# Eight early gathers a tile in place of eleven, and no wait between gathers behind the streaming

**Trace summary.** One profiled execution on the slowest core, in us unless ns is written; L12 is line 12 of the kernel. 1 busy time (PEld: TensorE's weight loads), 2 busy tenths in 40 slices (PEclk: granted clock), 3 DMA queues, 4 the chain that ended last, 5 costly groups with the idle time before them and its releaser, 6 DMA issues.

```text
span 1617.5 us, 24712 instructions; the slowest of 8 cores (1565.5 to 1617.5 us)
## 1 busy us (share of the span) xinstructions
PE 874.6 (54%) x8521; PEld 546.7 (34%) x8521; DVE 998.6 (62%) x3178; ACT 166.0 (10%) x711; POOL 753.1 (47%) x786
## 2 busy tenths in 40 slices
PE   7899888899998968796886766500000000000000
PEld 6455555556655635464454444300000000000000
DVE  5499898888888876554865535652323253056565
ACT  4465110010110100010000000100000000000000
POOL 4464200000000155531555555555774645787773
PEclk9999999999999979998997988855555555555555
DMA  8998999999999989898998887314121111211121
GB/s 266 287 329 296 282 322 318 324 313 323 323 327 323 324 269 311 290 335 286 309 292 245 276 237 230 116 39 145 49 67 32 43 30 36 67 46 43 42 52 33
DMA packets 88467, 334.72 MB, mean 207 GB/s; under 512 B 18271, under 2 KB 43222, under 8 KB 55054
## 3 DMA queue, kind: packets, MB, share of 16 engines
q1 hardware_dynamic: 41246, 274.60, 50.6%
q0 software_dynamic: 21488, 40.18, 10.7%
q10 hardware_dynamic: 25600, 18.28, 4.2%
HBM read 316.53 MB, written 19.81 MB: 208 GB/s over the span
## 4 chain that ended last, share of the span: by engine, by line
issue 27%; DMA 25%; DVE 23%; DVEq 11%; POOL 10%; PE 1%; POOLq 1%; ACTq 1%; PEld 0%; ACT 0%; SPq 0%; PEldq 0%
DMA adj_sb<-tab,own_list 8%; POOL adj_sb L515 8%; DMA adj_sb<-tab,adj_sb 7%; DVE col L902 4%; DVE best L926 3%; DMA adj_sb<-ctab_early 2%; DVE top L900 2%; DMA adj_sb<-tab,part_list 2%; DVE code_sb L904 2%; DMA adj_sb<-tab,own_lane_list 2%; DVEq L930 2%; DMA adj_sb<-in_adj 2%; DVEq L907 1%; DMA ctab_early<-rows,idx 1%; DVEq L901 1%
## 5 line engine op out<-in xcount | busy, mean ns | idle before, releaser
L652 PE MATMUL sum_ps<-hparts,adj_sb 128*128 128x384 bf16 x4096 | 831.5, 333 | 82.6 <-DMA adj_sb<-in_adj 47.2
L653 PE MATMUL code_ps<-w,adj_sb 128*128 128x8 bf16 x4096 | 710.1, 173 | 5.2 <-issue 5.1
L652 PEld LDWEIGHTS sum_ps<-hparts,adj_sb 128*128 128x128 bf16 x4096 | 409.2, 100 | 387.9 <-issue 103.5
L653 PEld LDWEIGHTS code_ps<-w,adj_sb 128*128 128x128 bf16 x4096 | 397.0, 97 | 7.1 <-issue 6.8
L515 POOL DMA_INDIRECT adj_sb<-tab,adj_sb x184 | 186.0, 1011 | 137.9 <-DMA adj_sb<-tab,adj_sb 73.4
L490 POOL DMA_INDIRECT ctab_early<-rows,idx x39 | 38.8, 996 | 381.6 <-DVE idx L1007 379.5
L584 POOL DMA_INDIRECT adj_sb<-tab,own_list x118 | 142.2, 1205 | 38.0 <-DMA adj_sb<-tab,own_list 31.8
L698 PE MATMUL turn_ps<-lanes_sum,to_row 128*16 128x129 f32 x2 | 0.6, 410 | 219.9 <-DVEq L1225 219.9
L515 POOL DMA_INDIRECT adj_sb<-tab,part_list x79 | 80.0, 1012 | 58.3 <-issue 34.4
L532 POOL TENSOR_TENSOR adj_sb<-adj_sb 128x2048 f32<-128x2048 f32 (+1 forms) x18 | 74.2, 4146 | 57.6 <-DMA adj_sb<-in_adj 57.6
L900 DVE MAX8 top<-code_sb 128x8 f32<-128x512 f32 x138 | 95.6, 693 | 8.7 <-issue 1.8
(11 more groups left out here) (196 smaller groups left out, 1144.0 us busy)
## 6 DMA issues: line engine op xcount, KB each, us to landing
adj_sb<-in_adj SPq DMA_DIRECT2D x256, 1024.0 KB
tab<-zero ACTq DMA_DIRECT2D x8, 528.0 KB
adj_sb<-in_xT SPq DMA_DIRECT2D x4, 1024.0 KB, 10.9
tab<-out_sb ACTq DMA_DIRECT2D x64, 64.0 KB
rows<-in_x ACTq DMA_DIRECT2D x63, 64.0 KB
adj_sb<-tab,adj_sb POOLq DMA_INDIRECT x203
adj_sb<-ctab_early ACTq DMA_DIRECT2D x1, 2050.0 KB, 37.1
adj_sb<-tab,own_list POOLq DMA_INDIRECT x118
```

Source lines behind the costliest of these rows:

```text
L652: pe.matmul(sum_ps[b][:, 0:HW], a, hparts[:, jb * HW:(jb + 1) * HW], start=jb == 0, stop=False)
L653: mm = pe.matmul(code_ps[b][:, jb:WORDS:TILES], a, w8[:], start=jb == 0, stop=jb == TILES - 1, skip_group_check=True)
```

**Timings so far.**

| what | before |
|---|---|
| time, median of 3 runs | 1620.98 us (1608.71, 1620.98, 1702.86) |
| profiled execution: time, span | 1619.28 us, 1617.5 us |
| PE, DVE, ACT, POOL busy | 54%, 62%, 10%, 47% of the span |
| chain that ended last: issue, DMA, DVE, DVEq, POOL | 27%, 25%, 23%, 11%, 10% |
| list table loaded back (`adj_sb<-ctab_early`), issue to landing | 37.1 us |
| last early gather of the chain, from, to | 1132.62 us, 1135.36 us |
| POOL busy, 1000 to 1040 and 1040 to 1080 us | 23.40 us, 23.58 us |
| PE busy, 1000 to 1040 and 1040 to 1080 us | 30.02 us, 3.20 us |

**Computes.**

```
# layer 0
h   = x @ weight
out = relu(adj @ h + bias)
pool[i] = max over j with adj[i, j] != 0 of out[j]
x = layernorm(x + pool)
# layer 1
cos = beta * (x @ x.T) / (|x| |x|.T + 1e-7)
P   = softmax(cos where adj is set)
x = layernorm(x + P @ x)
```

**Patch.** PACE goes from 11 to 8. The late gathers and the gathers of layer 1 lose `one_by_one()`, the wait for the gather in front, and with it the count of `issued` that it needs. The early gathers keep it.

```
-    PACE = 11
+    PACE = 8
...
                 for s, ids in enumerate(columns):
-                    one_by_one()
                     pool.indirect_dma_start(out=got_late[b][:, s * F:(s + 1) * F], out_offset=None, in_=tab0,
-                                            in_offset=bass.IndirectOffsetOnAxis(ap=ids, axis=0),
-                                            engine_sem=issued).then_inc(got0[b], 16)
+                                            in_offset=bass.IndirectOffsetOnAxis(ap=ids, axis=0)).then_inc(got0[b], 16)
...
                 for s, ids in enumerate(columns):
-                    one_by_one()
                     pool.indirect_dma_start(out=got[b][:, s * TW:(s + 1) * TW], out_offset=None, in_=tab1,
-                                            in_offset=bass.IndirectOffsetOnAxis(ap=ids, axis=0),
-                                            engine_sem=issued).then_inc(got1[b], 16)
+                                            in_offset=bass.IndirectOffsetOnAxis(ap=ids, axis=0)).then_inc(got1[b], 16)
```

**After the run.** The kernel now needs 1.3% more time.

The change makes the kernel slower: 1634.03 us median against 1613.2 us, 20 executions of each; the ratio is 1.0132 with a 95% interval of 1.0095 to 1.0169. The profiled execution of after has a span of 1622.0 us on core 1. In some executions of every kernel the cores of one die end later at a lower granted clock: ratios and the table leave these out, and the profiled execution of before is one of them (clock 0.774 on cores 0 to 3 against 0.789, core 1 at 1617.5 us where its median is 1609), so a stage of it is compared here, and not its end.

The account below looks back on a forecast made before the run. GpSimd was taken to bound the kernel from the middle of the streaming to the last early gather. 1621 us less 15 (early gathers) and 7 (waits behind the streaming) gave about 1599 us, range 1576 to 1622.

Parts of the forecast that it names:

- the engine that bounds everything behind the streaming: Behind the streaming: GpSimd's idle time lost by dropping the waits counted as gain, 5 to 8 us on the path.
- 15 us: Early gathers with PACE 8: they end 15 us sooner, from about 20 us at tile 39 less some 5 us.
- the floor that the stream sets: Streaming up to tile 39: the stream allows 16.2 us a tile, though GpSimd would need 15.4 us.
- 5 us off for waits between tiles: Second set of early gathers: GpSimd waiting for the stream between tiles loses some 5 us.
- the 55 gathers behind tile 60: Early gathers that no longer fit in the second set move behind tile 60, at the same 1.77 us each.
- the streaming ends much sooner: End of the streaming: much sooner than before, while the early gathers end only 15 us sooner.
- The free wait: Gathers behind the streaming: the wait is nearly free, idle 0.32 us against 0.25; dropping it gains 5 to 8 us.
- the mean of 1.2 us of an own gather: Layer 1 gathers for the core's own rows: their long mean of 1.2 us stays.
- strongest way to the slow side: Second set waits out the stream at 16.2 us a tile, unwaited gathers crowd the queue: 1630 us; slower 0.07.

**Why the prediction was wrong.**

The forecast was 1599 us, in a range of 1576 to 1622, and the kernel took 1634. It started from 1621 us, the median of three executions; over 20 before takes 1613. So it foresaw a gain of 22 us, and 21 us were lost. Two steps failed, and the size of a third was too small.

**The main cause was not in the forecast.** It took GpSimd for the engine that bounds everything behind the streaming, and let every microsecond of idle time that it loses count as gain. That holds on one die only. On the other, which sets the time, VectorE falls into stretches in which each small instruction or drain takes about 0.73 us in place of 0.12, while GpSimd issues gathers. With the change cores 1 and 3 have such a stretch of 27 us, in place of 4.4 us, in the normalisation behind the fourth of the own tiles of layer 1 (128 rows each); VectorE ends last there, 32 us behind the last gather in place of 20. With the waits alone taken away, at the old pace, these two cores ended at 1620 and 1621 us where they had ended at 1609 and 1603, while the other die gained 19 to 25 us. With the pace alone changed, and every wait kept, the profiled execution has no stretch there, and these two cores ended at 1614 and 1615. With PACE 8 and the waits missing in layer 1 alone the two odd cores of the slower die ended at 1628 and 1630 us (before 1615 and 1608 on that chip). When GpSimd was made to stop in the midst of a stretch, VectorE was back to its old step 5 to 7 us later, and the normalisation took 12.6 us where the eight that weren't interrupted took 20.6 to 28.2. So a stretch needs the gathers to go on; that is shown. What starts it is open. The missing wait makes it come, but isn't needed for it: with PACE 8 and the waits missing in layer 0 alone, it showed in layer 1 on cores 2 and 3 of the one execution traced, with each gather there waiting, and 7 of 15 executions of before had one core some 20 us late. Nor do the gathers alone hold it: on core 1 of before VectorE was slow from 1483.7 to 1488.3 us and had its old step at 1542, with gathers all the way. Taking 20 small instructions out of the stretch gave back 6 us or so. Nor is it shown why in layer 1 it was nearly always the odd cores of one die. One difference stands in the trace: the odd cores issue a gather every 1.22 us, the even ones every 1.26. But the odd cores of the faster die do so too, without a stretch, and core 2, an even one, had it once.

The stretch isn't a lock on the shared ports. The Trainium skill, on its page "SBUF — State Buffer" (Who interferes with whom), says that a VectorE instruction with two inputs in SBUF contends with a GpSimd instruction that reads SBUF. The trace agrees with that rule for something else. These are a multiplication of VectorE and the gather that starts beside it, on core 1 of before:

```profile
1534.71 2.03 DVE L1219 TENSOR_TENSOR hparts<-adj_sb,weights 128x1792 f32<-128x1792 f32 x1
...
1534.92 2.64 POOL L584 DMA_INDIRECT adj_sb<-tab,own_list  x1 [0.27 <-DMA adj_sb<-tab,own_list]
```

The gather takes 2.64 us in place of 0.95. All 16 long ones among the 118 overlap such a multiplication, and this is why the mean own gather costs 1.2 us. In the stretch the gathers stay at 0.95 us and VectorE's instructions at 0.17; it is the drains between them that grow, and they stay long for 5 us and more with GpSimd at rest.

**The same slowness took the gain of layer 0.** The first run of late gathers, those of layer 0 behind the streaming, ended 16 us sooner on core 1 (1274 against 1290 us), but the scatters behind them wait for VectorE's normalisation, and began at 1297 in place of 1300 us; their wait went from 20.3 to 40.4 us. (With the pace alone changed the gathers ended at 1276, so most of these 16 us aren't owed to the missing waits. On core 0, where before had less of the slowness, it was 1265 against 1275 us, and 1288 against 1291 for the scatters.) On core 5, where VectorE isn't slow, the scatters began at 1261 in place of 1272 us.

**The pace brought no 15 us, it cost about 9.** The forecast had the scatter of tile 39 some 20 us sooner, since it took 16.2 us a tile as the floor that the stream sets, and let the second set of early gathers follow at the same distance; then it took 5 us off for waits between tiles. The scatter came even 36 us sooner, with 15.2 us a tile: at this place the stream set no floor. But the distance isn't fixed. The load of the class list, which must be there before the second set, took 58.8 us in place of 37.1, and VectorE waited 46.74 us for it with the work that GpSimd's next scatter needs. The second set started 6 us sooner on core 1 and up to 6 us later on others, and lost about 4 us in itself, near the forecast's 5. With the pace alone changed, every core ended 5 to 12 us later. That the 55 gathers behind tile 60 cost much what they cost before them was right: they stand 1.80 us apart, forecast 1.77. The 278 early gathers end at 1123 to 1134 us before and at 1129 to 1137 us after. That the streaming ends much sooner (995 us in place of 1042 on core 1) and nothing follows from it was right too. Why the load slowed was not tried; it ran while GpSimd still gathered, up to 711 us, which it didn't before.

**The free wait was not so free.** The forecast took 0.07 us a gather, 5 to 8 us in all on the path. Where nothing else is in the way, on the faster die, the kernel with the waits alone taken away gained 19 to 25 us. On core 5, in the kernel with both parts, the late gathers span 13 us less and the gathers of layer 1 11 us less. The mean hid it: most gathers lose nothing (0.27 us idle with and without the wait), but 27 of the 117 late ones idled 0.5 to 1.1 us, 12.6 us in all above the 0.27, and 12 of layer 1 another 4.8 us. The forecast also let the mean of 1.2 us of an own gather stay; it fell to 1.15 on core 5 (136.1 us busy in place of 141.7), since the gathers that lie beside VectorE's multiplications were held up for less. This was a mis-sized term, to the good side, and on the cores that count it was worth nothing.

The forecast's strongest way to the slow side, 1630 us, came near the time by luck, for its reasons aren't what happened: GpSimd didn't wait for the stream at each tile of the second set (most of its scatters stand 15.0 to 15.3 us apart, what their gathers take), and on core 5 an own gather landed 2.5 us after its issue, before 2.6, so there the queue wasn't crowded.

**What to carry to other kernels.**

Read the chain on every core before a change to the engine that seems to bound: here four cores gained 13 to 19 us, two stood still, and the two that set the time had another engine last. A wait that looks useless in its mean may pace two engines against each other; take it away on its own, and look at the small instructions of the neighbour. An earlier start of a large load is worth only what the load doesn't lose by what runs beside it then.

**What the runs showed of the hardware that was not expected.**

- VectorE has a slow mode on the slower die: about 0.73 us for each instruction or drain in place of 0.12, in stretches of a few us to some 50, with the instructions' own times unchanged. It appears in all kernels here between about 1150 and 1350 us, and on the other die it doesn't. In layer 1 it was over 5 to 7 us after GpSimd was made to stop issuing gathers, and a stop of 5.1 us was too short on one core. On another chip the slower die was the other one, and its odd cores had the stretch.
- An indirect gather of 128 rows occupies GpSimd for 0.95 to 1.00 us, and the next starts 0.27 us (odd cores) or 0.30 us (even cores) later, in most cases whether it waits for the one in front or not. In the streaming, where the gathers also have a bound on their indices, the distance is 0.77 us.
- The load of 2 MB on the queue of ACT held up the 64 KB store behind it: its issue took 29 to 30 us (`tab<-out_sb`, 722.05 before and 704.53 after) where it otherwise takes 0.33.
